# Values carried as 320 columns and spread on POOL, in a multi-source cross attention on eight cores

## The edit

The value tiles are kept as 320 columns in SBUF, in DRAM and in the load; POOL clears the two padded buffers once and spreads each batch's 320 columns into them with three copies. There is one landing buffer for the load, so SyncE waits for POOL before it loads the next batch's values. The bias is loaded once per row and broadcast by the operand. Output weights and bias are loaded at a step of SyncE's table, x of batch 1 is issued ahead of the copies of batch 0's queries, and every row of the table has new numbers.

```diff
-V_AT = (-567, -393, -310, -147, -23, 251, 269, 315, 438)
-V_PAD = (-904, -607, -595, -275, -147, 288, 291, 403, 506)
-V_STORE = (-931, -489, -391, -155, -27, 314, 391, 440, 510)
-BEGIN, END = -1003, 2788
+WO_LOAD = -2857
+V_AT = (-948, -493, -438, -152, 311, 329, 344, 353, 550)
+V_PAD = (-1213, -833, -537, 5, 351, 358, 401, 443, 554)
+V_STORE = (-580, -316, -25, 216, 362, 408, 500, 589, 604)
+BEGIN, END = -2877, 2806
...
-MAXIMUMS = (164, 324, 511, 691, 878, 1033, 1241, 1430)
-SOFTMAX = (413, 586, 767, 955, 1145, 1322, 1506, 1718)
+MAXIMUMS = (244, 416, 593, 778, 973, 1145, 1318, 1502)
+SOFTMAX = (490, 673, 851, 1046, 1204, 1375, 1558, 1738)
...
-V_LOAD = at(WEIGHTS, -18)
+V_LOAD = at(WEIGHTS, -223)
+V_FILL = at(WEIGHTS, -68)
...
-    v_rows = {s: nc.dram_tensor(f"v_rows{s}", [B, n, HEADS * 32], F32, kind="Internal").ap() for s, n in ((0, SEG[0][1]), (SMALLS, 2 * SEG[1][1]), (3, SEG[3][1]))}
+    v_rows = {s: nc.dram_tensor(f"v_rows{s}", [B, n, C], F32, kind="Internal").ap() for s, n in ((0, SEG[0][1]), (SMALLS, 2 * SEG[1][1]), (3, SEG[3][1]))}
...
-            v_pad = esb("v_pad", [P, NV, G, 4, 32], F32)
+            v_raw = esb("v_raw", [P, NV, C], F32)
...
+        v_land = sb("v_land", [NKEY, C], F32)
...
+                load_x(1)
                 for part in range(PARTS):
                     stack_queries(0, part)
-                load_x(1)
...
-                load_raw(WO)
-                sp.dma_start(bias_sb[:], source["bias"]).then_inc(bias_in, 16)
...
             def load_values(b, _):
-                i = b % HB
+
                 if b == 0:
                     context_done(sp)
-
-                if b >= HB:
-                    sp.wait_ge(v_done, 3 * (b - HB + 1))
+                else:
+                    sp.wait_ge(v_filled, b)
                 for s, rows in v_rows.items():
                     at, n = SEG[1][0] if s == SMALLS else SEG[s][0], rows.shape[1]
-                    sp.dma_start(v_sb[at:at + n, i, :, :].rearrange("p h d -> p (h d)"),
-                                 rows[b:b + 1, :, :].rearrange("o n d -> (o n) d")).then_inc(v_in[i], 16)
+                    sp.dma_start(v_land[at:at + n, :], rows[b:b + 1, :, :].rearrange("o n d -> (o n) d")).then_inc(v_in, 16)
+
+            def load_output_weights():
+                load_raw(WO)
+                sp.dma_start(bias_sb[:, :], source["bias"]).then_inc(bias_in, 16)
...
-                src = v_ps[v % VB][0:n, 0:C].rearrange("p (g j d) -> p g j d", g=G, j=4)
-                dst = v_pad[0:n, v % NV, :, :, :]
-                nc.vector.tensor_copy(dst[:, 0:G:2, :, 0:HD], src[:, 0:G:2, :, :])
-                nc.vector.tensor_copy(dst[:, 1:G:2, :, HD:2 * HD], src[:, 1:G:2, :, :])
-                nc.vector.tensor_copy(dst[:, G - 1, :, HD:2 * HD], src[:, G - 1, :, :]).then_inc(v_cast, 1)
+                nc.vector.tensor_copy(v_raw[0:n, v % NV, :], v_ps[v % VB][0:n, 0:C]).then_inc(v_cast, 1)
...
+            def fill_values(b, _):
+
+                i = b % HB
+                if b == 0:
+                    context_done(pool)
+                    nc.gpsimd.memset(v_sb[:, :, :, :], 0.0).then_inc(v_clear, 1)
+                    pool.wait_ge(v_clear, 1)
+                pool.wait_ge(v_in, 16 * len(v_rows) * (b + 1))
+                if b >= HB:
+                    pool.wait_ge(v_done, 3 * (b - HB + 1))
+                src = v_land[:, :].rearrange("p (g j d) -> p g j d", g=G, j=4)
+                dst = v_sb[:, i, :, :].rearrange("p (g j) d -> p g j d", g=G)
+                nc.gpsimd.tensor_copy(dst[:, 0:G:2, :, 0:HD], src[:, 0:G:2, :, :])
+                nc.gpsimd.tensor_copy(dst[:, 1:G:2, :, HD:2 * HD], src[:, 1:G:2, :, :])
+                nc.gpsimd.tensor_copy(dst[:, G - 1, :, HD:2 * HD], src[:, G - 1, :, :]).then_inc(v_filled, 1)
```

More of the change, by code:

```diff
@@ L85, in split_number @@
     return SPLITS.index(item) + 1
[L91 to L94, removed]
-MAXIMUMS = (164, 324, 511, 691, 878, 1033, 1241, 1430)
-SOFTMAX = (413, 586, 767, 955, 1145, 1322, 1506, 1718)
[L97 to L100, removed]
+LOADS = (-374, -11, 218, 348, 429, 605, 868, 977)
+INPUTS = (-151, 24, 340, 553, 732, 906, 1073, 1255)
+QUERIES = (141, 262, 438, 610, 794, 992, 1168, 1342)
+KEYS = (155, 176, 348, 551, 727, 926, 1099, 1268)
+MAXIMUMS = (244, 416, 593, 778, 973, 1145, 1318, 1502)
+SOFTMAX = (490, 673, 851, 1046, 1204, 1375, 1558, 1738)
+SUMS = (703, 867, 1065, 1229, 1399, 1590, 1751, 1946)
+WEIGHTS = (905, 1079, 1248, 1435, 1615, 1781, 1958, 2124)
+OUTPUTS = (1246, 1510, 1635, 1809, 2002, 2116, 2323, 2681)
+RESIDUALS = (594, 1035, 1453, 1605, 1726, 1903, 2047, 2156)
 def at(origin, *steps):
@@ L109 @@
 X_AT = at(INPUTS, 0)
[L110 to L125, removed]
@@ L126 @@
-M_LOAD = at(MAXIMUMS, 159)
-SCORES = at(SOFTMAX, 0, 0, 21, 24, 40, 47, 72, 80, 129, 132)
-EXPS = at(SOFTMAX, -8, -4, 18, 25, 51, 63, 75, 81, 110, 131)
-DENS = at(SUMS, 0)
[L130 to L138, removed]
-V_LOAD = at(WEIGHTS, -18)
@@ L140 @@
[L140 to L146, removed]
-RES_LOAD = at(RESIDUALS, 0)
[L149 to L154, removed]
-V_AT = (-567, -393, -310, -147, -23, 251, 269, 315, 438)
-V_PAD = (-904, -607, -595, -275, -147, 288, 291, 403, 506)
@@ L157 @@
-V_STORE = (-931, -489, -391, -155, -27, 314, 391, 440, 510)
-BEGIN, END = -1003, 2788
+X_LOW = at(INPUTS, 26)
+Q_AT = at(QUERIES, 0, 27, 43)
+Q_HIGH = at(QUERIES, 17, 37, 69)
+Q_LEFT = at(QUERIES, 11, 54, 87)
+Q_MID = at(QUERIES, 58, 81, 87)
+Q_LOW = at(QUERIES, 89, 96, 103)
+Q_LOAD = at(QUERIES, -29, -26, -17)
+K_LOAD = at(KEYS, 0, 18)
+MAX_AT = at(MAXIMUMS, 0, 26, 54, 75, 93)
+MAXIMA = at(MAXIMUMS, 35, 64, 78, 111, 113)
+MAX_HIGH = at(MAXIMUMS, 137)
+MAX_LEFT = at(MAXIMUMS, 142)
+MAX_MID = at(MAXIMUMS, 147)
@@ new lines @@
+MAX_LOW = at(MAXIMUMS, 150)
+MT_AT = at(MAXIMUMS, 162)
+MT_COPY = at(MAXIMUMS, 178)
+M_LOAD = at(MAXIMUMS, 111)
+SCORES = at(SOFTMAX, 0, 11, 45, 46, 70, 85, 98, 115, 138, 144)
+EXPS = at(SOFTMAX, 19, 41, 68, 70, 90, 92, 109, 130, 150, 169)
+DENS = at(SUMS, 0)
+DEN_COPY = at(SUMS, 31)
+INVERT = at(SUMS, 75)
+INV_HIGH = at(SUMS, 82)
+INV_LEFT = at(SUMS, 73)
+INV_MID = at(SUMS, 117)
+INV_LOW = at(SUMS, 101)
+INV_STACK = at(SUMS, 20, 46, 59)
+NORMS = at(WEIGHTS, 0, 6, 33, 53, 67, 76, 109, 116, 129, 135)
@@ new lines @@
+NORMALISE = at(WEIGHTS, 35, 58, 71, 83, 103, 111, 134, 138, 176, 179)
+V_LOAD = at(WEIGHTS, -223)
+V_FILL = at(WEIGHTS, -68)
+ATTENDS = at(WEIGHTS, 119, 187, 223)
+T_COPY = at(WEIGHTS, 128, 209, 260)
+T_LOW = at(WEIGHTS, 154, 213, 244)
+BIAS_AT = at(OUTPUTS, -58)
+O_AT = at(OUTPUTS, 0, 51)
+FINISH = at(OUTPUTS, 35, 85)
+OUT_STORE = at(OUTPUTS, 4)
+RES_LOAD = at(RESIDUALS, 0)
+WO_LOAD = -2857
+SPLIT_AT = (315, 350)
+K_AT = (-1087, -344, -73)
+KEY_HIGH = (-1194, 141, 334)
+KEY_REST = (-1190, 145, 338)
@@ L160 @@
+KEY_MID = (-833, 238, 490)
+KEY_LOW = (-829, 242, 494)
+V_AT = (-948, -493, -438, -152, 311, 329, 344, 353, 550)
+V_PAD = (-1213, -833, -537, 5, 351, 358, 401, 443, 554)
+V_STORE = (-580, -316, -25, 216, 362, 408, 500, 589, 604)
+BEGIN, END = -2877, 2806
 CHUNKS = ((0, 8), (8, 16), (16, HEADS))
@@ L220, in cross_attention @@
         wo_land, wo_lo = split_in_place(ctx, "wo", [P, NC, C])
-        bias_sb = sb("bias_sb", [P, 2, C], F32)
+        bias_sb = sb("bias_sb", [P, C], F32)
         den_sb = sb("den_sb", [NKEY, G, 32], F32)
@@ L290, in cross_attention @@
         small_proj, small_copied = sem("small_proj"), sem("small_copied")
-        v_zero, v_proj, v_cast = sem("v_zero"), sem("v_proj"), sem("v_cast")
+        v_proj, v_cast = sem("v_proj"), sem("v_cast")
         v_out = ring("v_out", NV)
@@ L295, in cross_attention @@
         x_in = ring("x_in", 2)
-        k_in, v_in, xres_in = ring("k_in", R), ring("v_in", HB), ring("xres_in", HB)
+        k_in, xres_in = ring("k_in", R), ring("xres_in", HB)
+        v_in, v_clear, v_filled = sem("v_in"), sem("v_clear"), sem("v_filled")
         x_high = sem("x_high")
@@ L340, in context_done @@
             eng.wait_ge(v_proj, NVT)
-            eng.wait_ge(proj_low, 3)
             for i in range(NV):
@@ L557, in iteration @@
                         step(b, x)
+                if now == WO_LOAD:
+                    load_output_weights()
             run(early, iteration)
@@ L673, in attend @@
                 if c == 0:
-                    pe.wait_ge(v_in[i], 16 * len(v_rows) * (b // HB + 1))
+                    pe.wait_ge(v_filled, b + 1)
                 t_bank_free("attend", b, c)
@@ L918, in store_v @@
                 act.wait_ge(v_cast, v + 1)
-                rows = v_pad[0:n, v % NV, :, :, :].rearrange("p g j d -> p (g j d)")
+                rows = v_raw[0:n, v % NV, :]
                 if s != SMALLS:
@@ L972, in _ @@
         def _(dve):
-            nc.vector.memset(v_pad[:, :, :, :, :], 0.0).then_inc(v_zero, 1)
             for i in range(R):
@@ L1065, in early @@
             def early():
-                dve.wait_ge(v_zero, 1)
                 dve.wait_ge(zeroed, R)
@@ L1137, in add_bias @@
```

(7 more changed lines are left out.)

## What the kernel has to compute

```python
# x: (64, 256, 320), context: (64, 120, 512), 20 heads of 16
residual = hidden_states
# context rows: 77 text, 4 object, 4 others, 35 image prompt
q = _heads(hidden_states @ to_q_w)
h_txt = _sdpa(q, _heads(ehs_txt @ to_k_w), _heads(ehs_txt @ to_v_w))
h_obj = _sdpa(q, _heads(ehs_obj @ to_k_object_w), _heads(ehs_obj @ to_v_object_w))
h_oth = _sdpa(q, _heads(ehs_oth @ to_k_others_w), _heads(ehs_oth @ to_v_others_w))
h_ip = _sdpa(q, _heads(ehs_ip @ to_k_ip_w), _heads(ehs_ip @ to_v_ip_w))
out = _merge(h_txt) + _merge(h_obj) + _merge(h_oth) + _merge(h_ip)
out = out @ to_out_w + to_out_b
out = (out + residual)
```

## Where the time went without the edit

| what | value |
|---|---|
| time of the profiled execution | 244.24 us |
| span of its slowest core (236.5 to 242.2 us over the cores) | 242.2 us |
| PE busy | 199.6 us (82%) |
| DVE busy | 147.7 us (61%) |
| ACT busy | 125.8 us (52%) |
| POOL busy | 107.2 us (44%) |
| moved by DMA | 39.91 MB, mean 165 GB/s |
| PE busy in 40 to 60, 60 to 80, 80 to 100 us | 16.2, 13.5, 16.4 us |
| PE busy in 140 to 160, 160 to 180 us | 19.7, 19.7 us |
| granted TensorE clock in 60 to 80 us | 0.74 |

### Profiler output for the unedited kernel

How to read it: one execution, slowest core, us unless ns; L and a number is a source line. 1 busy time by engine, 2 the same in 40 slices (tenths; PEclk the granted TensorE clock), 3 DMA queues, 4 the chain that set the end, 5 groups by cost and what they waited for, 6 DMA issues and landing times.

```text
span 242.2 us, 5052 instructions; the slowest of 8 cores (236.5 to 242.2 us)
## 1 busy us (share of the span) xinstructions
PE 199.6 (82%) x1887; PEld 153.9 (64%) x1887; DVE 147.7 (61%) x277; ACT 125.8 (52%) x287; POOL 107.2 (44%) x142
## 2 busy tenths in 40 slices
PE   0096989939918879879679899999999989999984
PEld 0086959938717648457467587778676756757553
DVE  3346045146505565455838897788597957777842
ACT  2445662225302775787826766848674855641220
POOL 0017572305701553636615636846733451535252
PEclk9999799997965988999979999999999999999999
DMA  6999548799995384844896913965726142334222
GB/s 117 283 297 312 160 126 225 213 294 290 237 256 124 116 208 119 194 109 103 206 190 154 231 46 81 240 162 146 202 83 183 54 122 98 99 106 134 85 72 112
DMA packets 33584, 39.91 MB, mean 165 GB/s; under 512 B 4124, under 2 KB 28404, under 8 KB 33560
## 3 DMA queue, kind: packets, MB, share of 16 engines
q1 hardware_dynamic: 32175, 36.95, 58.0%
q10 hardware_dynamic: 1385, 2.64, 3.0%
HBM read 17.89 MB, written 5.08 MB: 95 GB/s over the span
## 4 chain that ended last, share of the span: by engine, by line
PE 43%; DVE 16%; DMA 16%; ACT 7%; SPq 7%; issue 7%; POOL 2%; ACTq 1%; DVEq 0%; POOLq 0%
DMA q_stack<-q_part 8%; PE t_ps L665 6%; PE a_ps L618 6%; PE t_ps L678 5%; SPq L501 5%; PE r_ps L657 4%; DMA v_rows<-v_pad 4%; PE q_ps L595 4%; DVE p_sb L1007 4%; PE b_ps L645 4%; DVE m_sb L993 4%; DMA wk_land<-in_wk 3%; PE q_ps L599 3%; SPq L489 2%; PE q_ps L597 2%
## 5 line engine op out<-in xcount | busy, mean ns | idle before, releaser
L993 DVE TENSOR_REDUCE m_sb<-a_ps 128x8 f32<-128x616 f32 x80 | 46.1, 618 | 33.3 <-PE a_ps L618 33.1
L1007 DVE TENSOR_TENSOR p_sb<-r_ps,p_sb 120x512 f32<-120x512 f32 x80 | 51.5, 682 | 13.3 <-PE r_ps L657 12.6
L841 ACT ACTIVATE p_sb<-b_ps 120x512 f32<-120x512 f32 x80 | 45.1, 599 | 11.1 <-PE b_ps L645 10.7
L618 PE MATMUL a_ps<-k_stack,q_stack 96*128 96x120 bf16 x320 | 26.1, 230 | 15.1 <-DMA q_stack<-q_part 9.1
L1088 POOL TENSOR_TENSOR q_rest<-q_rest,q_part 128x256 f32<-128x256 f32 x24 | 16.4, 682 | 42.2 <-ACT q_rest L817 42.2
L618 PEld LDWEIGHTS a_ps<-k_stack,q_stack 96*128 96x128 bf16 x320 | 20.2, 105 | 19.6 <-DMA q_stack<-q_part 10.3
L645 PE MATMUL b_ps<-q_stack,k_stack 108*120 108x256 bf16 x160 | 29.1, 286 | 4.1 <-ACT p_sb L841 3.0
L1143 POOL TENSOR_TENSOR att_lo<-t_raw,att_hi 128x256 fp32r<-128x256 f32 x24 | 17.6, 733 | 33.1 <-ACT t_raw L888 32.9
L657 PE MATMUL r_ps<-inv_stack,bcast_sb 96*120 96x256 bf16 x160 | 29.9, 283 | 1.9 <-DVE p_sb L1007 1.9
L645 PEld LDWEIGHTS b_ps<-q_stack,k_stack 108*120 108x120 bf16 x160 | 17.1, 134 | 12.8 <-ACT p_sb L841 7.2
L595 PE MATMUL q_ps<-x_hi,wq_hi 128*128 128x256 f32 x66 | 21.7, 351 | 3.7 <-DVE wq_lo L1037 2.0
(11 more groups left out here) (133 smaller groups left out, 386.9 us busy)
## 6 DMA issues: line engine op xcount, KB each, us to landing
q_stack<-q_part SPq DMA_DIRECT2D x48, 192.0 KB, 3.5
k_stack<-k_blk SPq DMA_DIRECT2D x46, 90.0 KB, 3.3
x_sb<-in_x_t SPq DMA_DIRECT2D x8, 384.0 KB, 7.5
xres<-in_x SPq DMA_DIRECT2D x8, 320.0 KB, 3.1
out<-xres SPq DMA_DIRECT2D x8, 320.0 KB, 2.5
v_rows<-v_pad ACTq DMA_DIRECT2D x6, 320.0 KB, 8.9
v_sb<-v_rows SPq DMA_DIRECT2D x8, 192.5 KB
inv_stack<-inv_part SPq DMA_DIRECT2D x24, 64.0 KB, 2.2
```

What stands on the lines that cost most here:

```text
L618: last = nc.tensor.matmul(a_ps[:, bank, j * NKEY:(j + 1) * NKEY], q_stack[0:NROW, i, at, half * P:(half + 1) * P], k_stack[0:NROW, i, at, ...
L841: nc.scalar.activation(p_sb[:, b % PB, 2 * u:2 * u + 2, :], score_bank(PAIRS * b + u), ACT.Exp, scale=SCALE).then_inc(exp_done, 1)
L993: nc.vector.tensor_reduce(dst(first, first + 1), src[:, :, :, at:at + n], AX.X, ALU.max)
L1007: nc.vector.tensor_tensor(both, norm_bank(PAIRS * b + u), both, ALU.mult).then_inc(p_done, 1)
```

## Expected

Transfers were taken to bound the kernel between 36 and 100 us, TensorE's matmuls from about 125 us. From 244.2 us, minus 3 (maxima wait), minus 2.5 (query copies), plus 1.5 (delays) gave 240.2 us, range 235 to 247 us.

## Measured

The kernel now needs 3.1% less time.

The changed kernel takes 237.28 us (median of 11 executions) beside 244.98 us for the kernel before (10 executions on the same chip). The ratio is 0.969, 95% interval 0.965 to 0.973. The profiled execution took 238.11 us; its slowest core spans 235.8 us, and its cores spread from 226.7 to 235.8 us. Every ratio and every mean over several executions here leaves out those in which the cores of one die ran long at a lower clock, or which took over 1.5% more than the fastest of the same kernel; the medians are of all.

The account below looks back on a forecast made before the run.

Parts of the forecast that it names:

- x of batch 1: Its load, issued ahead of the first query copies: comes earlier but takes bandwidth from those copies; no size given.
- transfers set the pace until about 100 us: Between 36 and 100 us, where the change acts: TensorE waited 5.8 us for query copies, 5.1 us for VectorE's maxima.
- nothing gets shorter there: From about 125 us TensorE works almost without a gap; a batch costs what its matmuls cost, and none of that shrinks.
- late batches can't give an early gain back: The late batches are bound by TensorE, so time saved early stays saved; no size given.
- The bytes of the stores: Value stores: full tile from 320 to 160 KB, about 1.2 MB less in all, 4 to 6 us of transfer time.
- 5.5 us of two waits together: TensorE's early waits: minus 3 us of the wait for maxima and minus 2.5 us of the query copies.
- The wait for the maxima: TensorE's 5.1 us wait for VectorE's maxima, starting at a value store of 10.51 us: minus 3 us.
- The wait of VectorE for a store: VectorE's padding copy held by a value store: should mostly go, with four value tiles ahead of the first maxima, not five.
- POOL's copies: Three more copies per batch on POOL: 1.0 to 1.3 us, 8 to 10 us in all, ahead of need.
- VectorE's copy: VectorE loses two of three copies per value tile, about 0.35 us each time, off the path.
- The two early terms: Minus 3 us of the maxima wait and minus 2.5 us of the query copies, before 100 us.
- The 1.5 us of delays: Plus 1.5 us for value work among the first exponentials and POOL's copies ahead of its remainders.

## Review

### Why the prediction was right, and which of its steps were not

**The main cause.** Two halves of about the same size, which add. The 320-column values alone, under the old order of work, gave a ratio of 0.986 (0.981 to 0.992) to the kernel before; the new table alone, with padded values, gave 0.988 (0.978 to 0.998); both gave 0.969 (0.965 to 0.973), 244.98 to 237.28 us. In the mean span of the eight cores, over the executions behind the ratios, the values took 3.2 us off 239.7, the order 4.4 us, both together 8.9 us.

The values act by making the early transfers shorter, which takes idle time off TensorE (40.9 to 36.5 us). Under the old order the last query copy of batch 1 landed 6.1 us after its issue and not 9.2, and the first matmul on these queries started at 65.7 and not at 69.5 us (means over the cores).

The order did not bring them earlier (70.3 us). It took busy time off TensorE (199.3 to 192.5 us). From that first matmul to the first scores for exponentials 9.3 us became 7.3, because batch 0's transposition no longer stands behind batch 1's queries and three groups of maxima stand there and not four. From there to the first denominators 18.3 us became 16.6: all cores now hold the 2.4 GHz level there (mean granted clock 1.00, before 0.93), and the cores that held it before took 17.4 us. Behind the first denominators 143.1 us became 140.9; what did that is not shown.

**Where the kernel is bound.** The prediction said that transfers set the pace until about 100 us, that TensorE sets it later, that nothing gets shorter there and that late batches can't give an early gain back. The last held: with the values alone 3.8 us of earlier queries left 3.2 us of mean span over four executions (4.7 us in the one that was traced). That nothing gets shorter there did not hold. With the new order TensorE's busy time behind the first denominators fell, from 129.6 us before to 126.6 with padded values and 127.7 in the changed kernel, at mean granted clocks there of 0.97, 0.98 and 0.97.

**The bytes of the stores.** The prediction gave them 4 to 6 us of transfer time, and 5.5 us of two waits together. With wide stores put back into the changed kernel, everything else kept, it took 239.45 us and not 237.28. The two were measured beside different executions of the kernel before, and their ratios, 0.974 (0.962 to 0.986) and 0.969, do not part. The mean spans do, 233.3 and 230.8 us, and in the traces the queries were there 1.8 us later (68.6 and not 66.8 us). So the way was right, and 5.5 us was too much for the stores by themselves. Half the bytes did not halve the stores either: from issue to landing the median one took 8.9 us before and 7.6 us in the changed kernel, on the slowest core. The rest of the values' part under the new order (mean span 235.2 us with padded values, 233.3 us with wide stores only) lies in VectorE's copies, the narrower loads and the places of two loads. Of these only the place of x was tested; the others were not separated.

**The wait for the maxima.** The prediction took 3 us off for it. The first maxima came 2.0 us earlier in the mean of the cores (48.4 to 46.4 us). It was the order that did this, 46.9 us by itself; with the values alone they came at 48.2 us. And TensorE's wait for VectorE's maxima went from 5.1 to 3.6 us on the slowest core, while a new one of 4.0 us came for the low part of the maxima.

**The wait of VectorE for a store.** The prediction said that this wait should mostly go, since four value tiles and not five stand ahead of the first maxima. That step failed. VectorE's copies of the values waited 6.0 us for stores before, and 7.4 us in two waits after:

```profile
DMA v_rows<-v_raw: 7.4, 2
```

(From the view of the value buffer in the changed kernel: what ended the idle time before its instructions, us, times.) What changed is when: the long one ended at 46.7 us and no longer at 51.3 us, and it was the fourth value tile's, not the fifth's.

**POOL's copies.** The prediction gave them 1.0 to 1.3 us a batch, by a row of a subtraction with two inputs. Delays by them and by value work among the first exponentials stood with 1.5 us in the sum. They took less, 345, 294 and 237 ns, 0.88 us a batch, and 1.17 us once for clearing:

```profile
L1151 POOL COPY v_sb<-v_land x8: 337/345/347, 107.4 to 213.2; 120x192 f32<-120x192 f32 x8
L1152 POOL COPY v_sb<-v_land x8: 288/294/297, 107.7 to 213.5; 120x128 f32<-120x128 f32 x8
L1153 POOL COPY v_sb<-v_land x8: 231/237/242, 107.9 to 213.7; 120x64 f32<-120x64 f32 x8
L1144 POOL MEMSET v_sb<- x1: 1165/1165/1165, 106.1 to 106.1; 120x1280 f32 x1
```

No engine is listed as waiting for them, and the stretch in which the 1.5 us should have come, behind the first scores, got shorter. From 64 to 192 elements the copy grows by 108 ns, 0.84 ns for each element. The Trainium skill, "GPSIMD Engine Reference", section "3.1 Elementwise — side-by-side cycle accounting", states that an operation with two inputs is bound by the read port at about 2.6 cycles an element; a copy has one input, and the subtraction of 256 elements took 706 ns here, so the rows agree in direction.

**VectorE's copy.** One copy of 483 ns replaced 356, 280 and 214 ns, 0.37 us less for each tile (0.35 was forecast). The prediction had it off the path; no run separates it.

**x of batch 1.** Behind the query copies again, the kernel took 236.9 us, with a mean span of 231.3 us beside 230.8 us. The prediction gave this place no term in its sum, rightly as far as this tells.

**The sum.** Minus 3, minus 2.5 and plus 1.5 us gave 240.2 us; 237.28 us was measured, in the range of 235 to 247 us. The chance of faster by over 2% was 0.42, second to "within 2%" at 0.46. The gain of 7.7 us is nearly twice the 4.0 of the sum, so that the time lies in the range owes something to the range's width. The two early terms, 5.5 us together, are too large: in the mean of the cores batch 1's queries were there 2.7 us earlier, and in the kernel before both waits lie ahead of that point on the chain. The 1.5 us of delays did not come. The term that is missing is the order: the prediction took from the new table one value tile moved, and charged it for work it moved in among the exponentials. By itself the table gave 246.73 to 243.0 us. A part of that, 2.0 us in the mean of the cores, can be read by laying the two sequences of TensorE between the landing and the first scores side by side; the clock behind it and the late part can't be read from the table.

### What to carry to other kernels

In a kernel whose early part waits for transfers, bytes taken off one queue are paid back in transfers of another: look at what lands last on the chain, and not at the transfer that became shorter. When a table of work is new, list what the critical engine does between the last landing and the first instruction of the long bound part, before and after; work that stands behind a wait which it doesn't need is time given away, while work that only moves from one stretch to the next gains nothing. Split the critical engine's time into idle and busy: here one half of the change moved the one, the other half the other. And on eight cores judge by the mean over the cores beside the slowest one, over several executions.

### What the runs showed that was not expected

- The time of a kernel is that of its slowest core, and cores with the same program differ early. In the changed kernel's profiled execution, batch 1's queries were there between 64.08 and 69.01 us, and the spans lie between 226.7 and 235.8 us. The profile of the values under the old order with x late shows a slowest core of 241.6 us, 0.6 us less than before, while its mean is 4.4 us less (235.8 against 240.2 us).
- ScalarE could be freed of a wait of 3.6 us on the slowest core's chain, and the last query copy was issued only 0.6 us earlier in the mean of the cores (57.5 and 58.0 us); batch 1's queries were there at 66.5 and 66.8 us. This is of one traced execution, of 240.53 us.
- The same 1887 matmuls kept TensorE busy for 199.3 us in one order and for 192.5 us in the other, and only about half of that lies in the granted clock.
